# A wait between the two halves of each batch's row scatter in an attention and mixture-of-experts layer

## The chip, the cores and the metric

One core of one Trainium2 chip. The metric is the device time of one execution in microseconds, 632.44 us for the kernel before (median of 3 runs).

## What is computed

A transformer layer on 8 sequences of 256 tokens with 256 features, float32. Each half ends in a layer norm after the residual addition.

```python
# attention: 16 heads of 16, 4 groups of keys and values, causal, with a bias by distance
scores = einsum('bqgrd,bkgd->bgrqk', q, k) * scale + bias
o = einsum('bgrqk,bkgd->bqgrd', softmax(scores), v)
x = layernorm(x + o @ Wo.T)
# feed forward: 6 of 32 experts for each token, and one shared expert
scores = sigmoid(xf @ gate_w.T)          # the 4 best of 8 groups of experts, then the 6 best experts
c[token, idx] = w / sum(w) * 2.5
act = silu(xf @ w11[e].T) * (xf @ w33[e].T)
y = einsum('tei,te,edi->td', act, c, w22)
shared = (silu(xf @ sw1.T) * (xf @ sw3.T)) @ sw2.T
x = layernorm(x + y + shared)
```

## The kernel before, in words

The 2048 tokens are 16 tiles of 128, two tiles (t = 0, 1) to a batch b of 8. All engines run programs of their own that are ordered by semaphores. There are four stages.

Attention, with the router beside it. `attention_loop` runs a body for each batch on PE, ACT, DVE and SP. In body b, PE and the others do the attention of batch b, the output projection and layer norm of batch b-1 (`project_out`, `ln_stats`, `ln_apply`), and the routing of batch b-2: DVE's `router` in four parts (L1038 to L1119), PE's `gate` and `ranks`. The router's part 2 makes `onehot` (L1098), `chosen` (L1102) and `seen` (L1104, L1106); part 3 takes the ranks from PE and ends with `position` (L1118), the row of the DRAM tensor `routed` to which each token's copy for each of its 6 experts goes. SP loads x and stores and packs q and k through DRAM (`store_qk`, `pack`, read by PE at L503), and keeps x1 (`keep_x1`).

Dispatch, on POOL (`dispatch`, L1318 to L1331). For each batch, POOL copies the codes of the tokens into the row buffer (L1321; it waits for the scatters of the batch two before, L1320, and adds to `codes_copied`), waits for `position` (`gate_step`), and issues 12 indirect DMAs, 6 for t = 0 and 6 for t = 1. Each writes 128 rows of 275 floats from `rows[b % 4]` to `routed`. All 12 add 16 to `scattered[par]` when they have landed, par = b % 2, h = b // 2; between the sixth and the seventh POOL waits at L1327 until the first six have landed. Others that wait on `scattered`: DVE at L1032, before it overwrites a row buffer (for the batch four before), and SP at L436, for all scatters of all batches.

The shared expert. After the last body PE, ACT and DVE compute it in four blocks of 512 tokens (`shared_up` L631, `shared_silu`, `shared_act` L1163, `shared_down` L640, `shared_add` L1171, which adds to `sh_added`), with the rest of the routing between them. The expert weights are loaded in that stage, 9 parts by SP and 3 by ACT.

The experts. DVE works out 128 slots of 128 rows, each of one expert. SP, once it has seen all scatters and the table of slots (L434 to L437), loads `xg`, the rows of a slot (`load_slot`, L439 to L449), 8 slots ahead; from slot 8 on each load waits for `ey_ready` of the slot eight before. PE waits for `fin_step` and all 16 of `sh_added` (L673, L674), then transposes rows (`turn_rows`, L682), and goes through up, gate (L690) and down products (L706) slot by slot. ACT scales the result (L892), and POOL scatters it into `expert_out` (`send`, L1337). At the end the 6 parts of each token are loaded, summed, and normed.

Of the kernel before, what the change touches and what calls it, by code (L numbers as in the profile page):

```python
# [38 lines left out]
RGROUPS, TOPG, TOPK = 8, 4, 6  # L39
# [33 lines left out]
def need_apart(eng, semaphore, value, passed):  # L73


    need(eng, semaphore, value)
    if not isinstance(value, int):
        eng.sem_inc(passed, 1)
# [32 lines left out]
def build(nc, xT, x, wq, wk, wv, wo, bias, consts, gate_w, expert_weights, sw1, sw3, sw2, out):  # L111
    ctx, early = ExitStack(), ExitStack()
    with ctx:
# [3 lines left out]
        def sem(name):  # L117
            return ctx.enter_context(nc.semaphore(name))
# [158 lines left out]
        scattered = [sem(f"scattered{i}") for i in range(2)]  # L277
# [1029 lines left out]
        @block.gpsimd  # L1307
        def _(pool):
            pool.memset(empty[:, 0:DIM], 0.0).then_inc(pool_set_up, 1)
            pool.memset(empty[:, DIM:DIM + 1], float(NO_ROW)).then_inc(pool_set_up, 1)  # L1310
            pool.memset(empty[:, DIM + 1:ROW], 0.0).then_inc(pool_set_up, 1)
            pool.iota(codes[:], [[P * TOPK, TILES], [1, TOPK]], base=0, channel_multiplier=TOPK
                      ).then_inc(pool_set_up, 1)

            for i in range(ROW_BUFS):
                pool.memset(rows[i][:, :, AT_BASE:AT_BASE + 1], 0.0).then_inc(pool_set_up, 1)

            def dispatch(b, par, h):  # L1318

                need_apart(pool, scattered[par], 16 * 2 * TOPK * h, passed)  # L1320
                pool.tensor_copy(rows[b % ROW_BUFS][:, :, AT_CODE:AT_CODE + TOPK], codes[:, bass.ds(2 * b, 2), :]  # L1321
                                 ).then_inc(codes_copied, 1)
                need_apart(pool, gate_step, GATE_STEPS * b + GATE_STEPS, passed)
                need_apart(pool, codes_copied, b + 1, passed)
                for t in range(2):
                    if t == 1:
                        pool.wait_ge(scattered[par], 16 * TOPK * (2 * h + 1))  # L1327
                    for j in range(TOPK):
                        pool.indirect_dma_start(  # L1329
                            routed, bass.IndirectOffsetOnAxis(ap=position[b % ROW_BUFS][:, t, j:j + 1], axis=0),  # L1330
                            rows[b % ROW_BUFS][:, t, :], None).then_inc(scattered[par], 16)  # L1331

            pool.wait_ge(pool_set_up, 4 + ROW_BUFS)
            for b in range(BATCH):
                dispatch(b, b % 2, b // 2)

            def send(k, count):  # L1337
                need_apart(pool, ey_ready[k], count, passed)
                pool.indirect_dma_start(  # L1339
                    expert_out, bass.IndirectOffsetOnAxis(ap=out_row[:, k:k + 1], axis=0),  # L1340
                    ey[k], None, bounds_check=TOKENS * TOPK - 1, oob_is_err=False
                ).then_inc(ey_sent[k], 16)

            with pool.Fori(0, SLOTS // UNROLL) as i:
                count = pool.snap(i + 1)
                for k in range(UNROLL):
                    send(k, count)
# [58 lines left out]
```

## Time and profile before

| what | value |
| --- | --- |
| median of 3 runs | 632.44 us (627.26 to 636.39) |
| profiled execution | 629.4 us |
| its span, first to last instruction | 627.2 us |
| mean granted TensorE clock | 0.916 |
| busy: PE, DVE, ACT, POOL | 79%, 57%, 53%, 36% |

Times below are from one profiled execution, in us from the start of its span. PE is the matmul engine, PEld its weight loads, DVE, ACT and POOL the vector, scalar and GpSimd engines, SP the engine that issues most DMAs; SPq is its queue. In a line of the trace, out<-in names what an instruction writes and reads, [idle before <-releaser] how long its engine sat idle before it and what ended that. "issue" is time without a wait that the profile shows.

### The profile page before, as it was taken

Reading aid. Unit: us, or ns where it says so; the run is one execution under the profiler, and the core shown is the slowest. Engines: PE = TensorE matmul, PEld = TensorE weight load, DVE = VectorE, ACT = ScalarE, POOL = GpSimd, SP = SyncE. Lnnn points to the kernel's source line nnn. Section 1 sums busy time; section 2 is a strip of 40 time slices with the busy share of each in tenths; the row PEclk is TensorE's granted clock in tenths of the full one; section 3 lists DMA queues with packets and bytes.
Section 4 is the critical chain, followed back from the end, with each engine's and each line's share of the span. In section 5 each row is a group of like instructions: output and inputs, shape, how many; then the busy total and the mean of one; then the engine's idle time right before and its main releaser. Section 6 shows DMA issues by size and latency. Waiting matters only on the chain.

```text
span 627.2 us, 11939 instructions
## 1 busy us (share of the span) xinstructions
PE 492.7 (79%) x2806; PEld 374.6 (60%) x2807; DVE 355.0 (57%) x1744; ACT 332.5 (53%) x1093; POOL 222.8 (36%) x244
## 2 busy tenths in 40 slices
PE   4287786866776877748989999999999999985774
PEld 3165565645555655524547777777777777763563
DVE  3144759684858676654634554554555555543496
ACT  1178868775767777604104555555555555544033
POOL 0000000436051526265542554555555555545000
PEclk9779989888798788759999998999999999998697
DMA  4877599875575713169934443444444444420992
GB/s 132 195 196 224 127 254 246 218 188 171 125 184 141 188 53 116 55 235 416 418 101 124 143 138 111 144 130 149 124 133 136 137 146 142 135 65 8 418 415 98
DMA packets 67991, 107.87 MB, mean 172 GB/s; under 512 B 9189, under 2 KB 55018, under 8 KB 66416
## 3 DMA queue, kind: packets, MB, share of 16 engines
q1 hardware_dynamic: 54016, 75.15, 42.0%
q0 software_dynamic: 10752, 26.13, 12.3%
q10 hardware_dynamic: 3184, 6.13, 2.6%
q8 instruction: 18, 0.29, 0.2%
q14 instruction: 21, 0.17, 0.1%
HBM read 64.03 MB, written 43.33 MB: 171 GB/s over the span
## 4 chain that ended last, share of the span: by engine, by line
PE 52%; DVE 17%; ACT 8%; DMA 8%; issue 7%; another core or an unknown queue 4%; SPq 2%; POOL 1%; ACTq 0%; DVEq 0%; POOLq 0%
PE bank L690 18%; PE bank L706 10%; PE bank L631 5%; ACT probs L789 5%; PE bank L682 4%; DVE s_neg L967 3%; DMA k_scratch<-k_lo 2%; DMA k_pack<-k_scratch 2%; PE bank L471 2%; PE bank L698 2%; PE bank L503 2%; PE bank L640 2%; ACT pT L800 2%; PE bank L534 2%
## 5 line engine op out<-in xcount | busy, mean ns | idle before, releaser
L1329 POOL DMA_INDIRECT routed<-rows,position x96 | 93.8, 977 | 227.8 <-DVE position L1118 177.9
L1339 POOL DMA_INDIRECT expert_out<-ey_all,out_row x128 | 126.0, 984 | 126.0 <-issue 64.6
L690 PE MATMUL bank<-expert_w,xgT 128*128 x512 | 135.8, 388 | 10.7 <-issue 9.9
L789 ACT ACTIVATE probs<-s_neg,m_neg 128x128 f32<-128x128 f32 (+1 forms) x256 | 114.1, 453 | 56.7 <-DVE m_neg L967 56.7
L967 DVE CUSTOM_DVE_ANT_0 s_neg<-bank,bias_sb 128x128 f32<-128x128 f32 (+1 forms) x256 | 78.1, 353 | 62.1 <-PE bank L503 47.4
L690 PEld LDWEIGHTS bank<-expert_w,xgT 128*128 128x128 f32 x512 | 87.7, 191 | 35.3 <-issue 21.6
L892 ACT ACTIVATE ey_all<-bank,pick 128x256 f32<-128x256 f32 x128 | 60.7, 474 | 60.5 <-PE bank L706 43.3
L1243 DVE SCALAR_TENSOR_TENSOR pick_of<-xg,slot_e 128x12 f32<-128x12 f32 x128 | 29.9, 233 | 108.2 <-ACT eg L886 93.1
L706 PE MATMUL bank<-expert_w,eaT 128*128 x256 | 80.8, 398 | 5.9 <-issue 2.8
L503 PE MATMUL bank<-k_pack,q_pack 128*128 128x256 f32 (+1 forms) x128 | 59.5, 474 | 12.2 <-DMA k_pack<-k_scratch 11.1
L517 PE MATMUL bank<-cst,probs 128*128 128x128 f32 x256 | 45.6, 308 | 27.1 <-ACT probs L789 19.3
L886 ACT ACTIVATE eg<-bank 128x128 f32<-128x128 f32 x128 | 35.6, 278 | 50.9 <-PE bank L690 39.1
L800 ACT ACTIVATE pT<-bank 128x512 f32<-128x512 f32 x96 | 56.3, 588 | 4.9 <-PE bank L517 3.1
L517 PEld LDWEIGHTS bank<-cst,probs 128*128 128x128 f32 x256 | 31.9, 154 | 38.1 <-ACT probs L789 28.6
L876 ACT ACTIVATE xgT<-bank 128x256 f32<-128x256 f32 x128 | 48.1, 376 | 9.3 <-PE bank L682 9.3
L789 ACT ACTIVATION_READ_ACCUMULATOR probs<-s_neg,m_neg 128x1 f32 x256 | 50.5, 197 | 0.0
L682 PE MATMUL bank<-cst,xg 128*128 128x128 f32 x256 | 49.0, 274 | 0.6 <-issue 0.6
L706 PEld LDWEIGHTS bank<-expert_w,eaT 128*128 128x128 f32 x256 | 38.5, 190 | 12.7 <-issue 11.1
L682 PEld LDWEIGHTS bank<-cst,xg 128*128 128x128 f32 x256 | 36.1, 142 | 13.8 <-issue 1.1
L520 PE MATMUL bank<-cst,probs 128*128 128x128 f32 x128 | 23.8, 316 | 25.6 <-ACT pT L800 21.0
L1264 DVE COPY eaT<-bank 128x128 f32<-128x128 f32 x128 | 36.4, 284 | 5.5 <-remote 3.9
L747 PE MATMUL bank<-expert_w,cst 128*128 128x256 f32 x96 | 26.7, 436 | 13.5 <-DMA expert_w<-expert_out 13.5
(155 smaller groups left out, 713.1 us busy)
## 6 DMA issues: line engine op xcount, KB each, us to landing
xg<-routed SPq DMA_DIRECT2D x128, 137.5 KB
expert_w<-expert_out SPq DMA_DIRECT2D x16, 768.0 KB
expert_w<-expert_weights SPq DMA_DIRECT2D x9, 1024.0 KB
q_pack<-q_scratch SPq DMA_DIRECT2D x32, 256.0 KB
routed<-empty SPq DMA_DIRECT2D x8, 550.0 KB, 12.3
k_pack<-k_scratch SPq DMA_DIRECT2D x16, 256.0 KB
expert_w<-expert_weights ACTq DMA_DIRECT2D x3, 1024.0 KB
xt<-xT SPq DMA_DIRECT2D x9, 256.0 KB
```

The source lines that it names most:

```text
L503: pe.matmul(SCORES[u][:, 0:2 * n], q_pack[par][:, 2 * g + pair, P * qb:P * qb + P], k_pack[par][:, g, :, 0:n], start=True, stop=True).then ...
L517: last = pe.transpose(pb[:, at:at + P], probs[g % 2][qb][:, r, 0:P], ident)
L682: last = pe.transpose((KV_BANK, Q_BANK)[at % 2][:, P * c:P * c + P], xg[at][:, P * c:P * c + P], ident)
L690: last = pe.matmul(S_BANK[k % 2][:, 0:2 * INTER], xgT[k % 4][:, c, :], w13_sb[c][:, bass.ds(e, 1), :].rearrange("p a n -> p (a n)"), start ...
L706: pe.matmul(DOWN[at % 2][:, 0:DIM], eaT[at % 2][:], w2_sb[:, bass.ds(e, 1), :].rearrange("p a n -> p (a n)"), start=True, stop=True).then_ ...
L789: act.activation(probs[g % 2][qb][:, 2 * pair + r, :], s_neg[u][:, r, 0:n], ACT.Exp, bias=m_neg[:, u, r:r + 1], scale=-1.0, accum_out=row_ ...
L800: act.activation(dst.rearrange("p r t -> p (r t)"), T_BANK[(3 * g + j) % 2][:], ACT.Copy).then_inc(pt_copied, 1)
L876: act.activation(xgT[at % 4][:].rearrange("p c t -> p (c t)"), (KV_BANK, Q_BANK)[at % 2][:, 0:DIM], ACT.Copy).then_inc(xg_copied[at], 1)
L892: act.activation(ey[at], DOWN[at % 2][:, 0:DIM], ACT.Copy, scale=pick[:, at, 0:1]).then_inc(ey_ready[at], 1)
L967: dve.tensor_tensor_reduce(out=s_neg[u][:, r, 0:n], in0=SCORES[u][:, n * r:n * r + n], in1=bias_sb[:, REP * g + 2 * pair + r, SEQ - n:SEQ] ...
L1329: pool.indirect_dma_start(routed, bass.IndirectOffsetOnAxis(ap=position[b % ROW_BUFS][:, t, j:j + 1], axis=0), rows[b % ROW_BUFS][:, t, :] ...
L1339: pool.indirect_dma_start(expert_out, bass.IndirectOffsetOnAxis(ap=out_row[:, k:k + 1], axis=0), ey[k], None, bounds_check=TOKENS * TOPK - ...
```

## The change

The wait of POOL between the sixth and the seventh scatter of a batch is taken out. The 12 scatters are then issued one after the other. Nothing else is changed.

```diff
                 for t in range(2):
-                    if t == 1:
-                        pool.wait_ge(scattered[par], 16 * TOPK * (2 * h + 1))
                     for j in range(TOPK):
                         pool.indirect_dma_start(
                             routed, bass.IndirectOffsetOnAxis(ap=position[b % ROW_BUFS][:, t, j:j + 1], axis=0),
                             rows[b % ROW_BUFS][:, t, :], None).then_inc(scattered[par], 16)
```

## Rows read from the trace of the kernel before

**Rows 1.** The page: busy time, tenths in 40 slices, chain that ended last

```profile
span 627.2 us, 11939 instructions
...
PE 492.7 (79%) x2806; PEld 374.6 (60%) x2807; DVE 355.0 (57%) x1744; ACT 332.5 (53%) x1093; POOL 222.8 (36%) x244
...
POOL 0000000436051526265542554555555555545000
...
PE 52%; DVE 17%; ACT 8%; DMA 8%; issue 7%; another core or an unknown queue 4%; SPq 2%; POOL 1%; ACTq 0%; DVEq 0%; POOLq 0%
```

**Rows 2.** Answer for line L1329: durations, and what POOL waited for

```profile
L1329 POOL DMA_INDIRECT routed<-rows,position x96: 967/972/1158, 111.1 to 324.3; - x96
...
  DVE position L1118: 177.9, 7
...
  DMA routed<-rows,position: 24.8, 8
```

**Rows 3.** Timeline of POOL: start, length, instruction, idle before and its releaser

```profile
124.77 0.97 POOL L1329 DMA_INDIRECT routed<-rows,position  x1 [6.11 <-DMA routed<-rows,position]
...
251.98 1.16 POOL L1329 DMA_INDIRECT routed<-rows,position  x1 [0.30 <-issue]
...
278.50 0.97 POOL L1329 DMA_INDIRECT routed<-rows,position  x1 [0.30 <-issue]
...
281.75 0.99 POOL L1329 DMA_INDIRECT routed<-rows,position  x1 [0.78 <-issue]
...
294.63 0.97 POOL L1329 DMA_INDIRECT routed<-rows,position  x1 [5.52 <-DMA routed<-rows,position]
...
317.93 0.97 POOL L1329 DMA_INDIRECT routed<-rows,position  x1 [3.85 <-DMA routed<-rows,position]
...
324.30 0.97 POOL L1329 DMA_INDIRECT routed<-rows,position  x1 [0.30 <-issue]
```

**Rows 4.** Chain that ended last, us 315 to 333: start, length, what

```profile
315.70 7.10 PE bank L631 x16
...
328.04 3.74 PE bank L640 x16
331.78 0.56 issue
```

**Rows 5.** Timeline of the engines where the expert stage begins

```profile
328.02 15.96 SPq L443 DMA_DIRECT2D xg<-routed  x12
...
331.81 0.42 DVE L1171 TENSOR_TENSOR x_sum<-bank,x_sum 128x256 f32<-128x256 f32 x1 [0.44 <-PE bank L640]
...
332.34 0.63 PE L682 MATMUL bank<-cst,xg 128*128 128x128 f32 x4 [0.56 <-issue]
```

**Rows 6.** Waits of the DMA queue of SP: total us, times, longest

```profile
SPq L436 <- DMA routed<-rows,position: 34.1, 1, 34.1
```

**Rows 7.** DMA issues: size, median us from issue to landing

```profile
wk_sb<-wk ACTq DMA_DIRECT2D x1, 128.0 KB, 2.9
```

**Rows 8.** Answer for line L503, first reader of k_pack: what PE waited for

```profile
  DMA k_pack<-k_scratch: 22.6, 2
```

**Rows 9.** Timeline of DVE and POOL around us 224

```profile
223.43 0.55 DVE L1098 TENSOR_TENSOR onehot<-top_idx,cst 128x384 f32<-128x384 uint32 x1
223.43 0.59 POOL L1321 CAST rows<-codes 128x12 f32<-128x12 int32 x1
...
224.70 0.80 DVE L1102 TENSOR_REDUCE chosen<-onehot 128x64 bf16<-128x384 f32 x1 [0.72 <-DVE onehot L1098]
```

**Rows 10.** Timeline of DVE around us 252, and us 278

```profile
251.74 0.55 DVE L1098 TENSOR_TENSOR onehot<-top_idx,cst 128x384 f32<-128x384 uint32 x1
252.85 0.83 DVE L1102 TENSOR_REDUCE chosen<-onehot 128x64 bf16<-128x384 f32 x1 [0.56 <-DVE onehot L1098]
...
277.80 0.55 DVE L1098 TENSOR_TENSOR onehot<-top_idx,cst 128x384 f32<-128x384 uint32 x1
...
279.22 0.17 DVE L1104 TENSOR_TENSOR seen<-seen,chosen 128x32 bf16<-128x32 bf16 x1
```

## The prediction

> **What bounds the kernel now.** I read the page first, then what POOL waited for, POOL's timeline, and last the chain at the point where POOL's last result is wanted. PE is busy 79% of the span and holds 52% of the chain, POOL 36% and 1% [rows 1]. The reader is to see in the tenths that POOL's scatters into `routed` lie in slices 8 to 21, where POOL is far from full. The answer for the changed line says what POOL waits for: 177.9 us for `position` of DVE, that is for the router, and 24.8 us in 8 waits for its own scatters [rows 2]. These 8 are the waits that the change removes, one in each of the 8 dispatches. So they are real, and the question is only whether somebody waits for what POOL does later because of them.
>
> **What the change removes.** The instruction wait in front of the second six scatters of a batch (t = 1). Nothing is added: 96 scatters are issued before and after, in one order. The gaps, as POOL's timeline has them for batches 0 to 7, are 6.11, 1.77, 1.99, 1.92, 1.76, 1.90, 5.52 and 3.85 us (shown: the ones of batches 0, 6 and 7) [rows 3]. Without the wait the gap is the one that stands between any two scatters, 0.30 us [rows 3], so POOL loses 24.8 - 8 x 0.30 = 22.4 us of idle time. Where each of it goes:
>
> Batches 0 to 5. The next dispatch starts by `position` of DVE, not by POOL. The tightest place is batch 6: its first scatter starts at 281.75 with only 0.78 us of idle before it [rows 3], so POOL came from batch 5 just ahead of it. Even there it is the router that releases it: `position` of batch 6 ends at 281.40 in the timeline of DVE, 0.35 us ahead of that scatter. Batch 5 done 1.60 us sooner makes the 0.78 into 2.4. Gain: 0. Who else waits for these scatters? DVE's writing of x1 (L1032) for the one four batches on, and POOL's copy of codes (L1320) for the one two batches on; neither shows up as a wait in the trace. Gain: 0.
>
> Batch 6. It would end 5.22 us sooner (5.52 - 0.30), and POOL would wait that much longer for `position` of batch 7, which comes out of PE's ranks and DVE's router. Gain: 0.
>
> Batch 7. Here something does wait: SP stands in L436 for the last scatter, 34.1 us [rows 6], before it issues the first load of expert rows at 328.02 [rows 5]. The second six start at 317.93 [rows 3]; without the wait they start 3.55 us sooner (3.85 - 0.30), the last one ends at 325.27 - 3.55 = 321.72, and with the same 2.75 us from there to SP's first load (328.02 - 325.27) SP starts at 324.5. That is the one place where the change can pay. But what does PE do meanwhile? The chain there is not SP's: it is PE with the shared expert from 315.70, 3.74 us of it from 328.04 to 331.78, then 0.56 us, then the first transposition of rows [rows 4]. The 0.56 us end with DVE's last addition L1171 (331.81 + 0.42 = 332.23) and PE starts at 332.34, 0.11 us later [rows 5]: it was waiting for `sh_added`, not for rows. Were the rows there? They were issued at 328.02, 4.32 us before. The trace shows no landing for them in a view; a load of about this size (128 KB, the rows are 137.5 KB) landed in 2.9 us [rows 7], so I estimate 330.9, 1.3 us before DVE was done. The bounds on that price are the same row's 2.9 and the 4.32 us after which PE read them without another wait: at the upper end the rows and `sh_added` came together, and a gain is still 0, since DVE's 332.23 stands. The cover of the whole step is therefore the shared expert on PE and DVE. If it ended sooner than 330.9, up to 3.55 us would come out; it doesn't. After the change the rows lie ready 4.8 us before they are wanted instead of 1.3, and what is late next is the same `sh_added`. Behind the first slots, the loads go by when ey is free, so a head start of SP is lost within eight slots.
>
> **What shifts beside it.** Earlier scatters use POOL at other moments than before, and DVE shows that it notices. In batch 3 the copy of codes on POOL (L1321) starts with DVE's `onehot` at 223.43 and takes 0.59 us; DVE's next instruction starts 0.72 us late instead of 0.03 [rows 9]: price 0.69 us. In batch 4 a scatter starts at 251.98, inside `onehot` (251.74 to 252.29), and takes 1.16 instead of 0.97 [rows 3]; DVE's next is 0.56 us late [rows 10]: price 0.53 us. Other `onehot`s, as that at 277.80, are followed without a gap. What does the shift do to these? Everything of t = 1 comes sooner by the gap less 0.30. Batch 3's copy moves from 223.43 to 221.81 and leaves `onehot` alone: -0.69. Batch 4's scatter moves from 251.98 by 1.46 to 250.52 and is done before `onehot`: -0.53. Batch 5's scatter of 279.78 (the one after 278.50 [rows 3]) moves by 1.60 to 278.18, inside the `onehot` of 277.80 to 278.35 [rows 10]: +0.53, and the copy moves to 279.16, beside `seen` at 279.22 [rows 10]: 0 to +0.3. The others meet no such instruction, by the timelines. Sum: -0.69 - 0.53 + 0.53 + 0 = -0.7 us, with bounds of -1.2 (no new meeting) and +0.8 (the old two stay and the new ones come), and all of it on DVE instructions that stand in the chain.
>
> That POOL and DVE take turns is also what the Trainium skill says, "SBUF — State Buffer", section "Who interferes with whom": a DVE instruction with two inputs in SBUF contends with a GpSimd instruction that reads SBUF, and the one that comes second is blocked for the whole length. By that rule each of batches 0 to 7 could lose or win a whole `onehot` of 0.55 us by where POOL stands; the two meetings of [rows 9, 10] bear out the contention, the unharmed ones limit it to cases where POOL starts inside the instruction. This rule speaks against issuing more densely, and is the slower rival below.
>
> **Sum.** Profiled execution 629.4 us (span 627.2 and 2.2 around it). Attention and routing: -0.7. Start of the expert stage: 0. Rest: 0. That gives 628.7 in the profiled execution's own terms. It lies 3.0 us below the median of the three runs, 632.44, so the forecast for a median is 632.44 - 0.7 = 631.7. The three runs spread from 627.26 to 636.39, 9.1 us, far more than anything above.
>
> **Rivals.**
> A, the last dispatch is on the path after all: PE's 0.56 us would have ended with rows, and the shared expert's tail (L640, L1171) would also come sooner by some indirect way. Then 3.55 us come out, 631.7 - 3.55 = 628.2. For it: SP's single wait of 34.1 us [rows 6]. Against: PE starts 0.11 us after DVE's last addition [rows 5].
> B, slower: POOL meets DVE more often. A dense row of 12 scatters (12 x 1.28 = 15.3 us) now falls on the router's two-input instructions wherever its tail lies. It decides from the point where the tail of a dispatch starts an instruction inside `onehot` or `seen`; price 0.53 to 0.69 us per meeting [rows 9, 10], at most one in each of the 8 dispatches, 8 x 0.69 = 5.5 us: 632.44 + 5.5 = 637.9. For it: two of eight did so before. Against: in six of eight `position` fixes where the dispatch lies, and its tail moves by under 2 us in five.
> C, the change doesn't do what it says: with up to 12 scatters on their way POOL, or the DMA queues that take its descriptors, hold back, and the wait comes back as a longer scatter. In batch 6 six were on their way for 5.5 us and none of the six was longer than 0.99, so six are borne. Time 632.4. If the DMA engines are what holds back, other loads would be late instead; the nearest is `q_pack` and `k_pack` of a later batch, loaded beside batch 0's scatters, and PE waited for `k_pack` only twice in all [rows 8], both at the start (before us 50), so about half a batch of slack (over 10 us) lies there against a shift of 5.8.
>
> **Chances.** Forecast 0.70; A 0.08; B 0.12; C 0.10. The time is the forecast's, 631.7. Its range is bounded below by A (628.2) less the 2 us by which two medians of such runs may differ, 626, and above by B, 638. A measurement of this kernel can tell about 2%, that is 12.6 us, from no change. No case comes near: A moves 0.7%, B 0.9%. I leave 0.02 for faster (something like A in several stages at once), 0.03 for slower (crowded DMA queues holding up attention) and 0.95 for within 2%.
>
> **What would show it.** In the profile after: the 8 waits of L1329 for its own scatters are gone and POOL's idle before it is about the same in sum, since the wait for `position` grows; batch 7's last scatter ends near 321.7; SP's first load of rows starts near 324.5; PE's first transposition still starts near 332 (less up to 1 us), right after L1171. DVE's gaps ahead of `chosen` in batches 3 and 4 are gone and one appears in batch 5. The prediction is wrong if PE's first transposition comes over 2 us sooner or later, if a scatter takes clearly over 1.2 us, if PE waits for `k_pack` in the middle of attention, or if the median moves by over 6 us.

## The result, and the profile after

The kernel after takes 663.37 us in the median of 10 runs (661.09 to 667.00), against 631.66 us (627.26 to 636.94, 10 runs) for the one before on the same chip: a ratio of 1.051 with an interval of 1.047 to 1.055. Taking out a wait made the kernel slower by 5%; the prediction was 631.7 us, no change. The profiled execution took 662.52 us, its span is 660.4 us.

The page of the kernel after: span, busy time (share, instructions) and shares of the chain.

```profile
span 660.4 us, 11939 instructions
...
PE 509.6 (77%) x2806; PEld 379.5 (57%) x2807; DVE 354.6 (54%) x1744; ACT 331.6 (50%) x1093; POOL 222.3 (34%) x244
...
PE 49%; DVE 16%; ACT 9%; issue 9%; DMA 7%; another core or an unknown queue 7%; SPq 2%; POOL 1%; DVEq 0%; ACTq 0%; POOLq 0%
```

PE's busy time grows from 492.7 to 509.6 us and its share falls from 79% to 77%, with the same 2806 matmuls [rows 1]. In the chain, "issue" rises from 7% to 9% and "another core or an unknown queue" from 4% to 7%. The kernel runs on one core, so that second name can't be another core: it marks an engine that started without an event that the profile can match to a producer. In the prediction I passed over this row; it turns out to be the one that matters.

Busy time by stretch, of the kernel after and then of the one before, both cut at PE's first transposition of expert rows. The columns are us, busy time of PE, PEld, DVE, ACT and POOL, then the granted clock, DMA share and GB/s.

```profile
core 0: us, PE busy (x) PEld busy (x) DVE busy (x) ACT busy (x) POOL busy (x), PEclk, DMA share, GB/s
50.00:368.00 318.00, 229.22 (x1434) 158.39 (x1426) 182.34 (x914) 166.73 (x604) 95.15 (x103) 0.85 0.57 169
368.00:651.00 283.00, 253.36 (x1264) 200.75 (x1264) 150.33 (x734) 141.02 (x410) 125.98 (x128) 0.97 0.48 154
```

```profile
50.00:332.00 282.00, 210.64 (x1443) 152.32 (x1442) 182.66 (x914) 168.82 (x608) 95.61 (x103) 0.90 0.65 191
332.00:618.00 286.00, 255.42 (x1264) 201.95 (x1264) 150.81 (x735) 141.07 (x410) 125.98 (x128) 0.96 0.49 155
```

The experts take 283 us after and 286 before. All of the loss lies ahead of them: 318 us against 282. DVE, ACT and POOL have the same work there (182.3, 166.7 and 95.2 us against 182.7, 168.8 and 95.6). PE's granted clock was lower too, 0.85 against 0.90, and its busy time there 18.6 us more; 36 us can't come from that alone.

What POOL waited for at the changed line, answer for L1327 of the kernel after (L1329 before):

```profile
L1327 POOL DMA_INDIRECT routed<-rows,position x96: 968/972/1141, 110.1 to 355.8; - x96
...
  DVE position L1118: 232.2, 7
```

The 8 waits for its own scatters are gone, the longest scatter is 1.14 us, and POOL now waits 232.2 us for `position` instead of 177.9 [rows 2]. The change does what it says, and POOL is no more on the path than it was. What POOL waits for has become late:

The timeline of POOL after, batches 5 to 7 (start, length, instruction, idle before and its releaser).

```profile
291.92 1.07 POOL L1327 DMA_INDIRECT routed<-rows,position  x1 [18.02 <-DVE position L1118]
...
306.07 0.97 POOL L1327 DMA_INDIRECT routed<-rows,position  x1 [0.30 <-issue]
...
308.04 0.99 POOL L1327 DMA_INDIRECT routed<-rows,position  x1 [0.78 <-issue]
...
322.08 0.97 POOL L1327 DMA_INDIRECT routed<-rows,position  x1 [0.31 <-issue]
...
341.73 0.99 POOL L1327 DMA_INDIRECT routed<-rows,position  x1 [18.47 <-DVE position L1118]
...
355.80 0.97 POOL L1327 DMA_INDIRECT routed<-rows,position  x1 [0.30 <-issue]
```

The scatters follow each other at 1.28 us, twelve in a row, and 24 in batches 5 and 6 with one gap of 0.78 us. Batch 7 starts at 341.73; before it was 306.7. The eight dispatches start at 110.1, 148.2, 184.7, 223.2, 258.6, 291.9, 308.0 and 341.7; before at 111.1, 141.7, 175.3, 206.8, 236.5, 264.0, 281.7 and 306.7. Six of the seven intervals grew, by 2.9 to 8.7 us, and one shrank by 1.6; the last start is 35.0 us later.

Where it goes shows on PE and its readers in batch 1. The timeline of the kernel before and then of the one after, around the block of values beside batch 1's dispatch (L534: 32 matmuls with 32 weight loads, ended by the semaphore `pv_done`, which ACT's L775 needs):

```profile
150.00 1.51 PE L534 MATMUL bank<-pT,v_sb 128*32 128x256 f32 x32
...
150.81 0.97 POOL L1329 DMA_INDIRECT routed<-rows,position  x1 [1.77 <-DMA routed<-rows,position]
...
155.18 0.28 ACT L775 ACTIVATE v_sb<-bank 128x128 f32<-128x128 f32 x1 [3.43 <-remote]
```

```profile
155.50 1.05 PE L534 MATMUL bank<-pT,v_sb 128*32 128x256 f32 x11
...
156.83 0.42 PE L534 MATMUL bank<-pT,v_sb 128*32 128x256 f32 x2 [0.28 <-issue]
157.55 0.38 PE L534 MATMUL bank<-pT,v_sb 128*32 128x256 f32 x1 [0.30 <-issue]
...
159.67 0.42 PE L534 MATMUL bank<-pT,v_sb 128*32 128x128 f32 x3 [0.81 <-issue]
...
161.79 0.38 PE L534 MATMUL bank<-pT,v_sb 128*32 128x128 f32 x3 [1.71 <-issue]
...
162.29 0.97 POOL L1327 DMA_INDIRECT routed<-rows,position  x1 [0.30 <-issue]
...
163.94 1.08 PE L534 MATMUL bank<-pT,v_sb 128*32 128x128 f32 x3 [1.05 <-issue]
...
164.00 0.29 DVE L967 CUSTOM_DVE_ANT_0 s_neg<-bank,bias_sb 128x128 f32<-128x128 f32 x1 [11.54 <-remote]
...
164.33 0.40 ACT L789 ACTIVATE probs<-s_neg,m_neg 128x128 f32<-128x128 f32 x1 [10.91 <-DVE m_neg L967]
...
166.15 0.28 ACT L775 ACTIVATE v_sb<-bank 128x128 f32<-128x128 f32 x1 [0.94 <-PE bank L534]
```

Before, the block falls into POOL's gap and the one scatter behind it: 32 matmuls in 1.51 us. After, 11 go in 1.05 us, and then PE lets through one to three at a time, mostly 0.71 or 1.42 us apart. It still does so at 163.94, behind the end of POOL's last scatter (162.29 + 0.97 = 163.26), and the last five come at 165.37. No data is missing: "issue" is what stands before them. DVE stands still as well: it starts `s_neg` (L967) at 164.00 after 11.54 us of idle, though the last of PE's L503 ahead of it, which fill what it reads, ended at 155.57. That is 0.7 us after the end of the last scatter, and ACT's `probs` follow it. The trace also keeps the moment at which each semaphore counts up: the one that L503 adds to does so at 163.97 and not before, 8.4 us behind the end that the profile gives for the matmul. The profile matches no signal that is so late to its matmul and prints <-remote. As it works out the ends of matmuls and doesn't measure them, the trace can't tell whether the matmul itself was late or only its signal; "late signal" below stands for either.

The kernel before had the same thing in small, in the last line of the first fence: ACT starts L775 at 155.18, 3.43 us idle, <-remote, while PE's L534 had ended at 151.51 by its line and POOL was issuing; its signal is stamped 155.09.

Who waited longest, the waits of the kernel after (us in total, times, longest).

```profile
engine line waited for: us in total, times, longest us
...
DVE s_neg L967 <- remote: 58.4, 8, 13.1
...
PEld bank L534 <- issue: 38.2, 61, 2.0
...
ACT sh_g L856 <- remote: 22.9, 2, 12.1
PE bank L534 <- issue: 22.0, 30, 1.8
```

`s_neg` <-remote was 13.3 us in 5 waits before, and 58.4 in 8 now. L534 waited for "issue" 12.1 us in all before, and 60.1 now. The worst single place is in batch 6:

```profile
317.55 1.02 PE L631 MATMUL bank<-x1T_all,sw_sb 128*128 128x512 f32 x2
...
322.08 0.97 POOL L1327 DMA_INDIRECT routed<-rows,position  x1 [0.31 <-issue]
...
326.15 0.60 ACT L856 ACTIVATE sh_g<-bank 128x512 f32<-128x512 f32 x1 [12.12 <-remote]
```

ACT's `sh_g` starts at 326.15 after 12.12 us of idle, while the last of the matmuls of L631, whose result it reads, ended at 318.57 (317.55 + 1.02). POOL's run of 24 ended at 323.05.

And the expert stage. Timeline of the engines where it begins, and of SP:

```profile
367.51 0.43 DVE L1171 TENSOR_TENSOR x_sum<-bank,x_sum 128x256 f32<-128x256 f32 x1 [0.44 <-PE bank L640]
...
368.03 0.63 PE L682 MATMUL bank<-cst,xg 128*128 128x128 f32 x4 [0.56 <-issue]
```

```profile
359.58 1.47 SPq L443 DMA_DIRECT2D xg<-routed  x2
```

As in [rows 5], PE starts right behind DVE's last L1171 (367.51 + 0.43 = 367.94, and 368.03), and the rows' loads were issued 8.4 us before that.

### The profile page after: what moved, and what is told of

It is laid out like the page before. It is cut to its first block, busy times and chain, and to the rows that moved or that the text cites. A ratio compares the mean times of both kernels' runs of the same rounds, so it can differ in the third digit from the quotient of the medians.

```text
span 660.4 us, 11939 instructions
## 1 busy us (share of the span) xinstructions
PE 509.6 (77%) x2806; PEld 379.5 (57%) x2807; DVE 354.6 (54%) x1744; ACT 331.6 (50%) x1093; POOL 222.3 (34%) x244
## 4 chain that ended last, share of the span: by engine, by line
PE 49%; DVE 16%; ACT 9%; issue 9%; DMA 7%; another core or an unknown queue 7%; SPq 2%; POOL 1%; DVEq 0%; ACTq 0%; POOLq 0%
PE bank L690 16%; PE bank L706 9%; ACT probs L789 5%; PE bank L631 4%; PE bank L682 4%; PE bank L534 4%; DVE s_neg L967 3%; DMA k_pack<-k_scratch 2%; DMA k_scratch<-k_lo 2%; ACT pT L800 2%; PE bank L640 2%; PE bank L471 2%; PE bank L698 2%; DMA xt<-xT 1%
## 5 line engine op out<-in xcount | busy, mean ns | idle before, releaser
L1327 POOL DMA_INDIRECT routed<-rows,position x96 | 93.7, 976 | 259.8 <-DVE position L1118 232.2
L1337 POOL DMA_INDIRECT expert_out<-ey_all,out_row x128 | 126.0, 984 | 127.7 <-ACT ey_all L892 66.0
L967 DVE CUSTOM_DVE_ANT_0 s_neg<-bank,bias_sb 128x128 f32<-128x128 f32 (+1 forms) x256 | 78.1, 353 | 98.9 <-remote 58.4
L503 PE MATMUL bank<-k_pack,q_pack 128*128 128x256 f32 (+1 forms) x128 | 61.4, 488 | 12.7 <-DMA k_pack<-k_scratch 10.8
L517 PE MATMUL bank<-cst,probs 128*128 128x128 f32 x256 | 49.3, 320 | 22.8 <-ACT probs L789 17.0
L534 PE MATMUL bank<-pT,v_sb 128*32 128x128 f32 (+1 forms) x512 | 41.5, 380 | 22.1 <-issue 22.0
L517 PEld LDWEIGHTS bank<-cst,probs 128*128 128x128 f32 x256 | 33.8, 160 | 36.2 <-ACT probs L789 27.3
L706 PEld LDWEIGHTS bank<-expert_w,eaT 128*128 128x128 f32 x256 | 38.2, 189 | 12.2 <-issue 10.7
L534 PEld LDWEIGHTS bank<-pT,v_sb 128*32 128x32 f32 x512 | 19.4, 123 | 43.2 <-issue 38.2
## 6 DMA issues: line engine op xcount, KB each, us to landing
routed<-empty SPq DMA_DIRECT2D x8, 550.0 KB, 12.2
```

Source lines behind the costliest of these rows:

```text
L503: pe.matmul(SCORES[u][:, 0:2 * n], q_pack[par][:, 2 * g + pair, P * qb:P * qb + P], k_pack[par][:, g, :, 0:n], start=True, stop=True).then ...
L517: last = pe.transpose(pb[:, at:at + P], probs[g % 2][qb][:, r, 0:P], ident)
L534: last = pe.matmul(O_BANK[at:at + 32, P * kb:SEQ], v_sb[par][:, kb, g, col:col + 32], pT[g][:, r, :], start=(kb == 0 and odd == 0), stop=( ...
L706: pe.matmul(DOWN[at % 2][:, 0:DIM], eaT[at % 2][:], w2_sb[:, bass.ds(e, 1), :].rearrange("p a n -> p (a n)"), start=True, stop=True).then_ ...
L967: dve.tensor_tensor_reduce(out=s_neg[u][:, r, 0:n], in0=SCORES[u][:, n * r:n * r + n], in1=bias_sb[:, REP * g + 2 * pair + r, SEQ - n:SEQ] ...
L1327: pool.indirect_dma_start(routed, bass.IndirectOffsetOnAxis(ap=position[b % ROW_BUFS][:, t, j:j + 1], axis=0), rows[b % ROW_BUFS][:, t, :] ...
```

## One number for the experiments

For each run I give the length of the values blocks: from the first matmul of L534 to its signal `pv_done` in the trace. There are two to a batch, 16 in all; an undisturbed one takes 1.55 us, and 2.83 us at the lower level of the clock (as at 140.56, where the granted clock was 0.50 and the 32 matmuls took 2.79 us without a pause). The length holds two things: how long the 32 matmuls take, and how late their signal comes. In the kernel after, the matmuls of blocks 6, 8, 10 and 12 themselves took 9.7 to 11.0 us; those of block 14 took 1.85 us, and the rest of its 12.08 is a late signal. So is the whole excess of the kernel before's last block (matmuls 1.51 us, signal 6.39). The sixth, eighth, tenth, twelfth and fourteenth lie beside the dispatches of batches 0 to 4, the sixteenth beside batch 5's:

```
kernel   blocks 6, 8, 10, 12, 14, 16 (us)            expert stage starts
before   1.55   5.10   4.11   2.59   4.37   6.39     332.3
after    9.75  10.56  11.00  12.72  12.08   3.94     368.0
```

Summed over 16 blocks, what is above 1.55 us is 17.7 us before and 54.6 after: 36.9 us more, of the size of the loss (35.7 us at the start of the experts). It is not the same sum. In the first 15 blocks the excess grew by 39.3 us (52.2 against 12.9), and the start of the last one moved only by 27.2 (265.1 to 292.3); part was hidden by other work, and the rest of the loss comes between there and the experts, as at L856 above.

## Experiments

**Theory 1**: while POOL issues scatters back to back, PE's signals, and then its issue, are held up; what the wait did was to give PE a pause. **Rivals**: the landing of the first six is what mattered (queues or memory crowded by twelve on their way); or the moment at which scatters overlap the values block.

Four kernels, beside 633.17 us for the one before. The first has the pause without the wait. `idle` is a helper that the later runs use too; it only writes a tile of its own.

```diff
+            def idle(columns):
+                pool.wait_ge(pool_set_up, 4 + ROW_BUFS + len(idles))
+                pool.memset(idle_tile[:, 0:columns], 0.0).then_inc(pool_set_up, 1)
+                idles.append(columns)
...
                     if t == 1:
-                        pool.wait_ge(scattered[par], 16 * TOPK * (2 * h + 1))
+                        for _ in range(3):
+                            idle(512)
```

> The changed kernel with three POOL memsets of 512 columns (some 1.8 us of time, no wait for any scatter) between the sixth and the seventh scatter. Theory 1, the run length: scatters that POOL issues with only 0.3 us between them keep PE's results from being signalled, from about 2.5 us after the first until about 1.2 us after POOL pauses, and what the removed wait did was to pause. Then a pause of time alone does the same: 628 to 640 us, PE's values blocks (L534) finish in 1.6 to 6 us again instead of 10 to 13. Rival, landing: the removed wait kept more than six scatters from being on their way, and PE suffers from the number in flight. Then this stays near the changed kernel, 655 to 665 us, above all since the pause is shorter than the 6.1 and 5.5 us that the landing took in dispatches 0 and 6.

Measured: 634.71 us, ratio 1.003 (1.000 to 1.006), blocks 6.23, 4.59, 5.97, 4.58, 3.71 and 5.15 us. A pause of under 2 us (three memsets, 1.71 us) that waits for nothing gives back nearly all. It is as long as the wait was in most batches (1.76 to 1.99 us in five of the eight), so by itself it doesn't yet rule out that fewer scatters on their way are what helps; the next run does.

The second puts a small pause ahead of every scatter:

```diff
-                    if t == 1:
-                        pool.wait_ge(scattered[par], 16 * TOPK * (2 * h + 1))
                     for j in range(TOPK):
+                        idle(384)
```

> The changed kernel with one POOL memset of 384 columns ahead of every scatter, so that the distance between starts grows from 1.28 to about 1.7 us. Theory 1: the expert stage scatters at 1.63 us distance and PE's signals are on time there, so the holding-up goes away altogether: faster than the kernel before, 610 to 625 us. Rival, overlap: PE suffers as long as scatters are being issued or moved, whatever their distance; a dispatch now lasts 20 us instead of 15 and covers more of PE's work: 665 to 680 us.

Measured: 612.32 us, ratio 0.968 (0.964 to 0.972), faster than both kernels. POOL's timeline, then what L536 (L534 before) waited for, then the start of the expert stage:

```profile
112.33 0.97 POOL L1335 DMA_INDIRECT routed<-rows,position  x1 [0.17 <-issue]
113.30 0.44 POOL L1322 MEMSET idle_tile<- 128x384 f32 x1
113.90 0.97 POOL L1335 DMA_INDIRECT routed<-rows,position  x1 [0.16 <-issue]
```

```profile
  issue: 5.2, 21
```

```profile
313.00 3.64 SPq L445 DMA_DIRECT2D xg<-routed  x4
...
314.86 0.42 DVE L1173 TENSOR_TENSOR x_sum<-bank,x_sum 128x256 f32<-128x256 f32 x1 [0.44 <-PE bank L642]
...
315.39 0.63 PE L684 MATMUL bank<-cst,xg 128*128 128x128 f32 x4 [0.56 <-issue]
```

The pitch is 1.57 us in place of 1.28, so twelve scatters take 18.4 us instead of 15.1, and there are still no waits. PE's "issue" ahead of the values falls to 5.2 us, the blocks are 3.99, 2.37, 2.35, 2.94, 1.94 and 2.34, and the experts start at 315.39, 16.9 us sooner than before. What sets that start is again DVE's last addition (314.86 + 0.42). `s_neg` <-remote, 58.4 us after, does not occur. Scatters overlap the blocks as much as after, and a little longer: the rival of the overlap falls.

So does the rival of too many on their way. The trace keeps the DMA packets of POOL's queue; taken in order, 32 data packets belong to a scatter. By them 1.9 scatters in the mean, and at most 5, were still on their way when the next was issued, in the kernel after as in the spaced one, and the last packet of a scatter ended 3.3 us after its start in the kernel after and 4.1 us in the spaced one. The faster kernel has the slower landings.

The third makes the seventh scatter wait for PE's values block instead of for the landing:

```diff
-                    if t == 1:
-                        pool.wait_ge(scattered[par], 16 * TOPK * (2 * h + 1))
+                    if t == 1 and b < BATCH - 2:
+                        pool.wait_ge(pv_done, 4 * (b + 2) + 4)
```

> The changed kernel; in batches 0 to 5 the seventh scatter waits until PE's values block of the body that follows (pv_done) is finished, in 6 and 7 nothing waits. Theory 1: the values block finds a pause in five of six dispatches, its excess in the kernel before (14.8 us over 1.55 each) and in the changed one (about 48 us) goes, but 6 and 7 stay unbroken as in the changed kernel (PE lost about 9 us there): 620 to 638 us. Rival, landing: six at most are in flight in 0 to 5, twelve in 6 and 7: the same number, so this run does not tell them apart by itself; under the rival of plain overlap (position does not matter, only how long POOL scatters) it stays at 655 us or more.

Measured: 634.84 us, ratio 1.002 (0.999 to 1.006), blocks 2.87, 1.55, 2.45, 4.74, 3.70 and 4.45, excess 17.7 us, the same sum as before. It undoes the loss, but the gain that I hoped for isn't there: 634.84 lies at the slow end of what I expected. A run of six is still long enough to hold the block that starts beside it.

The fourth waits for the landing after every three:

```diff
-                    if t == 1:
-                        pool.wait_ge(scattered[par], 16 * TOPK * (2 * h + 1))
                     for j in range(TOPK):
+                        if j == 3 or t == 1 and j == 0:
+                            pool.wait_ge(scattered[par], 16 * (2 * TOPK * h + TOPK * t + j))
```

> The changed kernel with a wait for landing after every three scatters instead of after none (kernel before: after six). Theory 1: runs of three last 3.8 us, of which PE is held up in about 1.3 and released in the pause: faster than before, 612 to 628 us. Rival, overlap: no better than the kernel before, 632 us or slower, since the dispatches get longer by two more pauses of 1.8 us or more.

Measured: 639.17 us, ratio 1.011 (1.005 to 1.017). A miss: I expected 612 to 628. The answer for its L1329:

```profile
  DVE position L1118: 112.8, 2
  DMA routed<-rows,position: 97.7, 24
```

PE's signals came late less often (`s_neg` <-remote 3.1 us against 13.3 before) and the last block starts at 254.3, 11 us sooner than before, though the blocks' excess is 18.1 us as against 17.7: here the excess does not tell where the time went. But 24 waits took 4.1 us each and 97.7 in all. A dispatch takes up to 34 us, so the eight stand end to end but for one gap of 2.35 us ahead of batch 5, `position` is waited for only twice, and the last ends at 331.2. POOL has become the bound, which I had priced too low.

The next four kernels (beside 627.70 us for the one before) ask how long the pause has to be, whether the moved data matter, and what the old wait costs once PE is free. First a pause that is too short, then one that is long:

```diff
                     for j in range(TOPK):
+                        idle(64)
```

> As e2_spaced, but the memset ahead of each scatter has 64 columns instead of 384, so that the starts lie about 1.35 to 1.45 us apart (1.28 in the changed kernel, 1.58 in e2_spaced). Theory 1 (POOL needs a pause between two scatters, or PE's signals are held up until the run of scatters ends): if the pause has to reach some length, this is near the changed kernel, 650 us or more; if any pause lets PE through, near e2_spaced, 610 to 625 us. I expect the upper of the two halves, about 640. Rival (PE is hurt by what the scatters move, so rate alone counts): a rate 10% lower gives a tenth of what a rate 19% lower gave, so about 655 us.

```diff
                     for j in range(TOPK):
+                        idle(384)
+                        idle(384)
```

> As e2_spaced with two memsets of 384 columns ahead of each scatter: starts about 2.1 us apart, a dispatch takes 25 us, about a whole body. Theory 1: nothing is left to gain once PE is let through: 608 to 618 us, the values blocks (L534) all within 3 us. Rival (a share of PE's time is lost with each scatter, less the sparser they are): 600 to 607 us. Rival (the dispatch gets too long and batch 6 and 7 come late): over 618 us, the expert stage begins later than in e2_spaced.

Measured: the short one, pitch 1.30 us, 654.10 us, ratio 1.046 (1.036 to 1.056), blocks 8.62 to 12.62: as slow as after but for a little, and slower than the 640 that I expected. So it is not the added instruction that frees PE. It came out at the 655 us of the rival by which the moved data count; the narrow kernel below decides that one. The long one, pitch 2.05 us, 628.41 us, ratio 1.003 (0.999 to 1.007): blocks 6, 8, 10, 12, 14 and 16 of 1.55 to 2.94 us, the last starting at 252.9, 12.2 us sooner than before, and none of it reaches the end, since dispatches of 23.6 us chain from batch 5 on (254.3 to 277.9, 279.3 to 302.8, 304.2 to 327.6) and the experts start at 332.7. My 608 to 618 missed that; the rival "dispatch too long" was right.

The spaced kernel with the old wait kept:

```diff
                     if t == 1:
                         pool.wait_ge(scattered[par], 16 * TOPK * (2 * h + 1))
                     for j in range(TOPK):
+                        idle(384)
```

> As e2_spaced, and with the wait of the kernel before put back between the sixth and the seventh scatter. It tells what the wait is worth once the scatters are spaced. Theory 1: nothing, 609 to 617 us, the interval around e2_spaced. Rival, landing (the number in flight matters by itself): faster than e2_spaced by over 5 us.

Measured: 626.45 us, ratio 0.997 (0.993 to 1.001), against 0.968 without the wait. A miss again, I expected no difference. Its timeline of POOL in batch 5:

```profile
256.95 0.97 POOL L1337 DMA_INDIRECT routed<-rows,position  x1 [0.17 <-POOL idle_tile L1322]
...
264.40 0.97 POOL L1337 DMA_INDIRECT routed<-rows,position  x1 [0.16 <-issue]
...
272.26 0.98 POOL L1337 DMA_INDIRECT routed<-rows,position  x1 [0.16 <-POOL idle_tile L1322]
...
274.25 0.99 POOL L1337 DMA_INDIRECT routed<-rows,position  x1 [0.27 <-issue]
```

The seventh scatter starts 6.5 us after the sixth is over, in batch 6 even 9.9 us (283.11 and 292.98); dispatches 5 to 7 stand end to end, the experts start at 327.9. So the wait that this change removes does cost something, about 3% in the spaced kernel, where PE isn't held by what takes its place.

The narrow kernel is the one after, with 19 of 275 floats of a row scattered, padded and loaded; the 256 features that the experts need are left out.

```diff
-        routed = dram("routed", [EXPERTS * REGION + P, ROW])
+        routed = dram("routed", [EXPERTS * REGION + P, ROW - DIM])
...
-                            rows[b % ROW_BUFS][:, t, :], None).then_inc(scattered[par], 16)
+                            rows[b % ROW_BUFS][:, t, DIM:ROW], None).then_inc(scattered[par], 16)
```

> The changed kernel with rows of 19 floats instead of 275 in the scatters, in the pads and in the loads of expert rows (the 256 features of each token are left out of all three, so the experts work on other data); the number of scatters, of rows and of descriptors per scatter stays. If PE is held up by POOL's making of descriptors, the values blocks of bodies 2 to 7 still take 8 to 13 us and attention still lasts as long: first expert transposition at 350 us or later. If it is the moved data (140 KB per scatter, now 10 KB), they take 1.6 to 4 us and it comes before 325 us.

Measured: 661.25 us, a single run. What its L534 waited for:

```profile
  issue: 57.7, 80
```

57.7 us against 60.1 after, blocks 10.41, 10.48, 9.49, 12.57 and 12.28, experts at 367.1. With a fourteenth of the data nothing changes, so crowding by the moved bytes falls. The data packets of a scatter are halved with it, from 32 to 16 in the trace. What is left is what this kernel shares with the one after: POOL's issuing of 128 rows a scatter, every 1.28 us.

The last four (beside 632.04 us for the one before): in which batches, and where the edge lies.

```diff
-                    if t == 1:
+                    if t == 1 and b < BATCH - 2:
                         pool.wait_ge(scattered[par], 16 * TOPK * (2 * h + 1))
```

> The kernel before with its wait kept in batches 0 to 5 and taken out in 6 and 7 only. By the traces of before and after the 36 us that the expert stage begins later come as 27 us up to the last values block (batches 0 to 5) and 8 to 9 us behind it (the unbroken row of batch 6 beside the shared expert). If so: 8 us slower than before, 1.010 to 1.016 in the ratio. If the last two batches lose only what they lost because they began late, no difference: 0.997 to 1.003.

Measured: 632.28 us, ratio 1.003 (0.999 to 1.007), experts at 336.6: no measurable loss, where I expected some. The loss is made in batches 0 to 5. In the profile some shows behind them: from the last values block to the experts 71.9 us pass, against 67.2 before and 75.7 after, but the end of the kernel doesn't tell it apart from before. Batch 5 still has its pause here, so at most 18 scatters go end to end, where after had 24.

```diff
                     for j in range(TOPK):
+                        idle(192)
```

> As e2_spaced with 192 columns in the memset instead of 384: starts about 1.42 us apart. Starts at 1.29 and 1.32 us gave values blocks (L534) of about 10 us, at 1.58 us of 2 to 4 us. If POOL needs longer than some 1.35 us for the descriptors of one scatter, so that at 1.32 us the scatters run into each other and at 1.42 they don't: values blocks of 2 to 5 us and 0.97 to 0.98 of before. If the loss falls evenly with the distance: blocks of about 7 us, 1.01 of before.

```diff
                     for j in range(TOPK):
+                        idle(288)
```

> As e2_spaced with 288 columns: starts about 1.50 us apart. If there is an edge between 1.32 and 1.42 us, this is like e2_spaced or better by a shorter dispatch, 0.965 to 0.975 of before. If the loss falls evenly with the distance: blocks of about 5 us, 0.985 of before.

The best version once more:

> The kernel of e2_spaced once more, beside its neighbours and with more rounds: it is the version that beats both. 0.965 to 0.972 of before if e2_spaced stands; e6_long and e8_spaced_wait, which had no gain, ran in another call than e2_spaced, so if they told of the chip and not of themselves this one comes out near 1.0.

Measured, with the runs above, by the mean pitch of the scatters within a dispatch:

```
pitch us   ratio to before             blocks 6, 8, 10, 12, 14 (us)       kernel
1.28       1.051 (1.047 to 1.055)       9.75 10.56 11.00 12.72 12.08      after
1.30       1.046 (1.036 to 1.056)       8.62  9.87 10.63 10.73 12.62      short
1.42       1.029 (1.023 to 1.035)      10.65 10.57 10.53 11.04 11.11      192 columns
1.50       0.997 (0.993 to 1.001)       5.82  4.86  6.50  7.53  5.37      288 columns
1.57       0.968 (0.964 to 0.972)       3.99  2.37  2.35  2.94  1.94      384 columns
1.57       0.972 (0.967 to 0.977)       4.02  2.36  2.37  2.97  2.69      the same again
2.05       1.003 (0.999 to 1.007)       1.55  1.55  1.55  2.94  1.77      384 columns twice
```

The 192 columns did not lie beyond the edge, as I had expected of them: at 1.42 us the blocks are as long as at 1.28. But they are so for another reason. The timeline of that kernel beside batch 1's dispatch:

```profile
155.41 1.50 PE L536 MATMUL bank<-pT,v_sb 128*32 128x256 f32 x30
...
157.16 0.38 PE L536 MATMUL bank<-pT,v_sb 128*32 128x128 f32 x2 [0.25 <-issue]
...
166.06 0.28 ACT L777 ACTIVATE v_sb<-bank 128x128 f32<-128x128 f32 x1 [8.43 <-remote]
```

The 32 matmuls are over after 2.13 us by their lines, and their signal comes after 10.57. In the blocks 6 to 14 beside dispatches the matmuls took 1.51 to 2.79 us, and L536 waited for "issue" 9.4 us in all against 60.1 after. So 0.14 us more of pitch frees most of PE's issue and none of its signals. That the kernel takes less time than after shows behind the blocks: from the last one to the experts it needs 67.7 us (289.2 to 356.9), as before (67.2), where after needs 75.7. At 1.50 us, 288 columns, the blocks lie half-way, and the ratio of 0.997 missed the 0.965 to 0.985 that I had expected of it too: the late signals end somewhere between 1.42 and 1.57, and not at one sharp point. The spaced kernel gave 614.68 us (609.77 to 616.52) the second time, beside 632.04, so it is no chance of one set of runs. The spaced kernel without the wait is the best version found, 2.8 to 3.2% faster than before and, by the two ratios 0.968 and 1.051, 8% faster than after.

## Why the prediction was wrong, step by step

- **What POOL loses.** Right. The 8 waits are gone, the gap is 0.30 us in each, POOL's wait for `position` grew.
- **Batches 0 to 5, "Who else waits for these scatters?"** This is the step that failed. I looked for who waits *for* the scatters, found nobody and wrote "Gain: 0" for every batch. I never asked who is held up *while* they are issued. PE is: its signals come late and then its issue stops. The gap was the pause in which they got through. Its price was no term of the sum: +36.9 us of values blocks, 12.12 us of ACT's idle time at `sh_g` alone, and a start of the experts that came 35.7 us later.
- **Batch 6, "Gain: 0".** Wrong for the same reason: `position` of batch 7 came 35.0 us later.
- **Batch 7 and the start of the experts.** SP's first load comes 2.8 us after the last scatter (356.77 and 359.58), where I had 2.75. The reading of [rows 4, 5] held: after the change, and in the spaced kernel, the stage starts right behind DVE's last L1171, with rows in place. Only the time of it was off, 368.03 for "near 332", since all ahead of it had moved.
- **Meetings of POOL and DVE.** The forecast was -0.7 us with bounds of -1.2 and +0.8, all of it beside a shift of 35. DVE's busy time is 354.6 us against 355.0 [rows 1]. I did not follow the single meetings, as the router's place against the scatters changed in every batch.
- **Rival B, slower.** The right side and the wrong mechanism: "POOL meets DVE more often" had at most 5.5 us. The price of one dispatch was 0.69 us there; in fact it was 5.1 in the mean (the seven intervals between dispatches grew by 36.0 in all).
- **Rival C, the DMA queues.** It didn't come: no scatter above 1.14 us, and PE waited for `k_pack` as before, 22.1 us in 2 waits (22.6 in [rows 8]).
- **"No case comes near" 2%.** I gave 0.95 to no measurable change since every term that I had was small. The terms that I had were those of named waits. The trace had another sign: 4% of the chain [rows 1] under a name that makes no sense on one core. Its pieces in the chain of the kernel before, in order of time (start, length, what), which I had not looked at:

```profile
151.74 3.35 another core or an unknown queue
...
179.57 4.55 another core or an unknown queue
...
263.99 8.87 another core or an unknown queue
```

With one of 1.30 us at 185.37 and one of 4.02 at 211.50 between the last two, each of these begins with or inside a dispatch (141.7 to 158.2, 175.3 to 192.0, 206.8 to 223.4, 264.0 to 280.8). Laid beside POOL's timeline, they would have given the mechanism, if not its size.
- **The sum's own terms.** "It lies 3.0 us below the median" holds for the 629.4 of the profiled execution; the 628.7 of the sum lies 3.7 below. The forecast of 631.7 does not hang on it.
- **What would show it.** "PE's first transposition comes over 2 us sooner or later" was met by 35.7 us.

For contention, the prediction drew on the Trainium skill, "SBUF — State Buffer", section "Who interferes with whom". The section also says that PE and ACT never wait on anyone, and that DMA never contends with a compute engine. By that, the time would have been the forecast. The runs differ, and they decide: in the kernel after, PE takes 9.75 to 12.72 us to the signal of a block that takes 1.55 undisturbed. Whether an SBUF port has a part in it is not shown by any run here.

## What stays open

What inside the chip is held. The runs show that the number of bytes doesn't matter (narrow), that no landing is needed (pause, spaced), and that the pitch decides. In the packet records of the trace, the first packets of a scatter start 1.54 us after the scatter's start at the soonest, and about so from the fourth scatter of batch 1 on (up to 2.8 us for the first three), 0.6 us after the end that POOL's line shows (0.97). The Trainium skill, "Perfetto Trace Analysis", section "DMA Instruction — SWDGE (GPSIMD)", says of this line that its end is the moment when the last descriptor is written. That signals come on time only from somewhere between 1.42 and 1.57 us of pitch, a stretch that holds this 1.55, suggests that PE is held as long as the next scatter begins before the one ahead has handed its work on. This is argued, not shown, and it leaves out why PE's issue is freed already at 1.42: no run changed the number of rows in a scatter, and none had direct instead of indirect DMAs on POOL. Nor was the expert stage tried, where POOL sits idle ahead of its scatters (L1337) for 127.8 us in all, about half of it waiting for ACT.

## What to carry to other kernels

Before a wait is removed from an engine that issues DMAs, ask what runs while it stands still, not only who waits for it: here a 2 to 6 us pause of POOL carried PE through the stage. A release by "another core or an unknown queue" in a kernel on one core is a question to settle before predicting; put the other engines' timelines beside it. When a pause turns out to be useful, give it on purpose and evenly: a pitch longer by 0.3 us was worth 3%, one longer by 0.8 us nothing, since POOL then became the bound.

## What the runs showed of the hardware

- While POOL issues indirect scatters of 128 rows at 1.28 to 1.42 us each, PE's signals reach DVE and ACT late: `s_neg` <-remote took up to 13.1 us, and the signal of a block of 32 matmuls comes 8.6 to 12.7 us after its start instead of 1.55. At 1.57 us between scatters it comes after 1.9 to 4.0 us.
- PE's issue stops as well at 1.28 us: the 32 matmuls of four blocks took 9.7 to 11.0 us. At 1.42 us they took 1.5 to 2.8, with signals just as late.
- A longer run of scatters holds PE's signals longer: the longest block is 4.7 us where runs of three are issued, 6.4 with runs of six (before) and 12.7 with runs of twelve (after). Single scatters weren't tried.
- It is released soon after the run ends: DVE started 0.7 us after the end of batch 1's last scatter (163.26 and 164.00), ACT 3.1 us after that of batch 6.
- Landing isn't quick under this load: in the kernel that waits after every three, POOL stood 4.1 us in the mean (97.7 in 24 waits) and 10.2 at the longest.
